# The first block's rows in three expert layers: gathered by products with tables of ones, in one program with the routing

### What is the reference?

```python
x = x + _L0_ffn_ref(_layernorm(x, axis=-1), gate_w, c_fc, fc_bias, c_proj, proj_bias)

def _L0_ffn_ref(...):                       # l0f: 8 experts, 2 choices, 320 slots for each expert
    logits = xt @ gate_w
    top_logits, top_idx = jax.lax.top_k(logits, k)
    ...
    exp_rank = jnp.cumsum(exp_mask.reshape(k * n, E), axis=0) - 1
    ...
    exp_batches = jnp.einsum('nec,nd->ecd', sec_mask, xt)
    h = jnp.einsum('ecd,edh->ech', exp_batches, c_fc) + fc_bias
    h = jax.nn.gelu(h, approximate=False)
    exp_out = jnp.einsum('ech,ehd->ecd', h, c_proj) + proj_bias
    out = jnp.einsum('nec,ecd->nd', cb_weight, exp_out)

def _L2_ffn_ref(x, Wg, W1, b1, W2, b2):     # l2f: every choice is kept
    logits = xt @ Wg.T
    topk_logits, topk_idx = jax.lax.top_k(logits, TOP_K)
    w = jax.nn.softmax(topk_logits, axis=-1)
    ...
    y = jnp.einsum('te,teh->th', gates, o)
```

### What does the change do?

Routing and experts become one program, without the barrier between them. TensorE makes a row of numbers 1 to 128 on every partition by a product of ones with the triangle, and VectorE turns it into names of the first block's slots. From these and the slots VectorE makes, for each of the eight tiles of tokens, a table of ones that says which token goes to which slot of the first block; the product of the tokens with the tables is the first block's rows, already transposed. The other blocks' rows still go through DRAM. The first block's downward products are put ahead of the transposes of the second block's rows. The first block's weights are loaded in four transfers with signals of their own, the second block's ahead of the wait for the scatters. The parameters of later stages are loaded in six shares behind the results of the first six blocks (those of l2f behind its first block). The ternary weights of l0f are made on VectorE after the copy of the second block's rows, and their sums are taken across partitions on TensorE inside the second block's upward products.

```diff
-    RANKS, COUNTS = PS[:, 2048:2176], PS[:, 2560:2688]
+    RANKS, COUNTS, NAMES = PS[:, 2048:2176], PS[:, 2560:2688], PS[:, 3072:3200]
...
+        SLOT_NAMES, ONE_HOT = HT[0][:, 0, :], [HT[1][:, t, :] for t in range(TILES)]
...
+        def first_weights(sp, expert):
+
+            rows, w = stacked(layer + "_experts", expert), WEIGHTS[0]
+            for at, to in ((0, 2048), (4096, 4096 + HB)):
+                sp.dma_start(w[:, at:to], rows[:, at:to]).then_inc(S("first up"), 16)
+            for at, to in ((2048, 4096), (4096 + HB, EXPERT_ROW)):
+                sp.dma_start(w[:, at:to], rows[:, at:to]).then_inc(S("first down"), 16)
...
         with nc.Block(no_gpsimd_drain=True) as block:
             @block.sync
             def _(sp):
                 sp.dma_start(GATE_W[:], dram[layer + "_gate_w"]).then_inc(S("gate_w"), 16)
+                if not capacity:
+                    sp.wait_ge(S("slots"), 1)
+                first_weights(sp, expert_of(sp, 0))
                 side.load(aside)
-                if capacity:
-                    sp.dma_start(WEIGHTS[0], dram[layer + "_experts"][0:P, :]).then_inc(S("weights"), 16)
-                else:
-                    sp.wait_ge(S("slots"), 1)
-                    expert = sp.value_load(EXPERT_OF_BLOCK[0:1, 0:1], min_val=0, max_val=EXPERTS - 1)
-                    sp.dma_start(WEIGHTS[0], stacked(layer + "_experts", expert)).then_inc(S("weights"), 16)
-                for name, at, params in next_params:
-                    sp.dma_start(PARAM[:, at:at + width(params)], dram[name]).then_inc(PARAMS_LOADED, 16)
-                if layer == "l2f":
-                    whole = width(PARAMS_C[:5])
-                    sp.dma_start(PARAM[:, 0:whole], dram["params_c"][:, 0:whole]).then_inc(PARAMS_LOADED, 16)
-                    for half_ in range(2):
-                        sp.dma_start(PARAM[64 * half_:64 * half_ + 64, whole:width(PARAMS_C)],
-                                     dram["params_c"][0:64, whole:width(PARAMS_C)]).then_inc(PARAMS_LOADED, 16)
+                sp.wait_ge(S("y zero"), 1)
+                for u, (at, m) in enumerate(parts):
+                    sp.dma_start(slots_out[at:at + m, :], Y[1][0:m, u, :]).then_inc(S("zeros stored"), 16)
+                expert = expert_of(sp, 1)
+                fetch_up(sp, 1, expert)
+                fetch_down(sp, 1, expert)
                 sp.wait_ge(SCATTERED, 16 * 2 * TILES * turn)
-                for u, (at, n) in enumerate(parts):
-                    sp.dma_start(ROWS[0][0:n, u, :], slots_in[at:at + n, :]).then_inc(S("rows"), 16)
-                sp.wait_ge(S("rows"), 16 * len(parts))
-                sp.wait_ge(S("weights"), 16)
+                fetch_rows(sp, 1)
+                for n in range(blocks):
+                    if n + 2 < blocks:
+                        expert = expert_of(sp, n + 2)
+                        if n:
+                            sp.wait_ge(S("slots turned"), n)
+                        fetch_rows(sp, n + 2)
+                        sp.wait_ge(S("gelu"), (n + 1) * HB)
+                        fetch_up(sp, n + 2, expert)
+                    sp.wait_ge(S("y"), (n + 1) * n_parts)
+                    if n + 2 < blocks:
+                        fetch_down(sp, n + 2, expert)
+                    for u, (at, m) in enumerate(parts):
+                        sp.dma_start(slots_out[(n + 1) * size + at:(n + 1) * size + at + m, :], Y[n % 2][0:m, u, :])\
+                            .then_inc(S(f"y stored {n % 2}"), 16)
+                    for name, at, params in next_params:
+                        share = -(-width(params) // 6)
+                        if n < 6:
+                            cut = slice(n * share, min((n + 1) * share, width(params)))
+                            sp.dma_start(PARAM[:, at + cut.start:at + cut.stop], dram[name][:, cut]).then_inc(PARAMS_LOADED, 16)
+                    if n == 0 and layer == "l2f":
+                        whole = width(PARAMS_C[:5])
+                        sp.dma_start(PARAM[:, 0:whole], dram["params_c"][:, 0:whole]).then_inc(PARAMS_LOADED, 16)
+                        for half_ in range(2):
+                            sp.dma_start(PARAM[64 * half_:64 * half_ + 64, whole:width(PARAMS_C)],
+                                         dram["params_c"][0:64, whole:width(PARAMS_C)]).then_inc(PARAMS_LOADED, 16)
+                sp.wait_ge(S("y stored 0"), 16 * n_parts * ((blocks + 1) // 2))
+                sp.wait_ge(S("y stored 1"), 16 * n_parts * (blocks // 2))
+                sp.wait_ge(S("zeros stored"), 16 * n_parts)
 
             @block.gpsimd
             def _(pool):
...
                 nc.tensor.matmul(RANKS, K["tri"], CHOICE.rearrange("p n e -> p (n e)"), start=True, stop=True)
                 nc.tensor.matmul(COUNTS, K["ones"], CHOICE.rearrange("p n e -> p (n e)"), start=True, stop=True)\
                     .then_inc(S("counts"), 1)
-                side.sizes_tensor(pe)
-                pe.wait_ge(S("rows"), 16 * len(parts))
-                turn_slots(ROWS[0])
+                nc.tensor.matmul(NAMES, K["ones"], K["tri"], start=True, stop=True).then_inc(S("names"), 1)
+                for t in range(TILES):
+                    pe.wait_ge(S("one hot"), t + 1)
+                    for q in range(DC):
+                        last = nc.tensor.matmul(TURNED[q][:, 0:size], XN_ALL[:, t, q * P:(q + 1) * P], ONE_HOT[t],
+                                                start=(t == 0), stop=(t == TILES - 1))
+                last.then_inc(S("first turned"), 1)
...
+                def up(n):
...
+                    else:
+                        pe.wait_ge(S("first up"), 32)
+                        pe.wait_ge(S("first slots"), DC)
+                    for j in range(HB):
+                        k = n * HB + j
...
+                        if n == 1 and j == 5:
+                            side.sizes_tensor(pe)
+                    if n and n + 1 < blocks:
+                        turn_rows(n + 1)
+
+                def turn_rows(n):
+                    pe.wait_ge(S(f"rows {n % 2}"), 16 * n_parts * loads(n))
+                    turn_slots(ROWS[n % 2])
...
+                up(0)
+                down(0)
+                turn_rows(1)
+                for n in range(1, blocks):
+                    up(n)
+                    if n > 1:
+                        down(n - 1)
+                down(blocks - 1)
...
             @block.scalar
...
+                for n in range(blocks):
+                    if n:
+                        act.wait_ge(S(f"w1 {n % 2}"), 32 * loads(n))
+                    else:
+                        act.wait_ge(S("first up"), 32)
...
-                c.go(nc.vector.memset(Y[1], 0.0))
+                nc.vector.memset(Y[1], 0.0).then_inc(S("y zero"), 1)
                 dve.wait_ge(S("logits"), 1)
...
+                dve.wait_ge(S("names"), 1)
+                for at in range(0, size, P):
+                    n = min(P, size - at)
+                    c.go(nc.vector.tensor_scalar(SLOT_NAMES[:, at:at + n], NAMES[:, 0:n], at - 1.0, None, ALU.add))
...
                 nc.vector.tensor_copy(SLOT_TO, SLOT).then_inc(S("slots"), 1)
+                for t in range(TILES):
+                    c.go(nc.vector.tensor_scalar(ONE_HOT[t], SLOT_NAMES, SLOT[:, t:t + 1], None, ALU.is_equal))
+                    c.settle()
+                    nc.vector.scalar_tensor_tensor(ONE_HOT[t], SLOT_NAMES, SLOT[:, TILES + t:TILES + t + 1], ONE_HOT[t],
+                                                   ALU.is_equal, ALU.add).then_inc(S("one hot"), 1)
                 c.do(nc.vector.tensor_tensor(WEIGHT[:], W, KEPT, ALU.mult))
-                side.vector(dve, c)
-                keep_slots(dve, 0, 0)
-        end()
...
-                    if n + 1 < blocks:
-                        pe.wait_ge(S(f"rows {(n + 1) % 2}"), 16 * n_parts * loads(n + 1))
-                        turn_slots(ROWS[(n + 1) % 2])
...
-                up(0)
-                for n in range(1, blocks):
-                    up(n)
-                    down(n - 1)
-                down(blocks - 1)
-
...
-            @block.vector
-            def _(dve):
+                dve.wait_ge(S("first turned"), 1)
+                for q in range(DC):
+                    nc.vector.tensor_copy(SLOTS_T[0][:, q, :], TURNED[q][:, 0:size]).then_inc(S("first slots"), 1)
+
...
+                add_bias(0)
                 turned(1)
+                side.vector(dve, c)
                 for n in range(1, blocks):
                     if n + 1 < blocks:
                         turned(n + 1)
-                    add_bias(n - 1)
+                    if n > 1:
+                        add_bias(n - 1)
                 add_bias(blocks - 1)
         end()
...
         def sizes_tensor(self, pe):
             pe.wait_ge(S("abs"), 2)
             nc.tensor.matmul(PS[:, 3072:3074], K["ones"], ABS[:], start=True, stop=True).then_inc(S("abs sums"), 1)
+            pe.wait_ge(S("sizes read"), 1)
...
```

(112 more changed lines are left out.)

### What does the profiler show before the change?

One profiled execution on the slowest core, in us unless ns is written; L12 is line 12 of the kernel. 1 busy time (PEld: TensorE's weight loads), 2 busy tenths in 40 slices (PEclk: granted clock), 3 DMA queues, 4 the chain that ended last, 5 costly groups with the idle time before them and its releaser, 6 DMA issues. The chain is left out here.

```text
span 1910.0 us, 23535 instructions
## 1 busy us (share of the span) xinstructions
PE 1428.0 (75%) x8677; PEld 1021.4 (53%) x8678; DVE 746.4 (39%) x2590; ACT 540.2 (28%) x1176; POOL 265.3 (14%) x270
## 2 busy tenths in 40 slices
PE   6999998419995489415988999729999836629993
PEld 3567766317773255204665666518877713417672
DVE  7662456640102464895265641120111146720102
ACT  2223764102120235125354531103222113102120
POOL 0001443040003106000222100030000032030003
PEclk9999999759997689756999999959999967859996
DMA  5120000254341310000000000034555330114432
GB/s 220 45 105 4 15 18 1 96 207 150 125 150 58 70 33 1 1 0 34 12 23 24 13 1 0 1 119 165 184 186 176 111 132 1 36 62 145 130 135 77
DMA packets 59651, 146.52 MB, mean 77 GB/s; under 512 B 16181, under 2 KB 40786, under 8 KB 50834
## 3 DMA queue, kind: packets, MB, share of 16 engines
q1 hardware_dynamic: 54930, 132.43, 20.2%
q0 software_dynamic: 4608, 12.59, 2.1%
HBM read 124.09 MB, written 20.89 MB: 76 GB/s over the span
## 5 line engine op out<-in xcount | busy, mean ns | idle before, releaser
L347 PE MATMUL PS<-work 128*128 128x256 f32 (+4 forms) x2312 | 535.4, 392 | 13.7 <-PEq L272 10.9
L347 PEld LDWEIGHTS PS<-work 128*128 128x128 f32 (+2 forms) x2312 | 420.4, 184 | 118.4 <-issue 27.5
L1553 ACT ACTIVATE work<-PS,work 128x256 f32<-128x256 f32 (+2 forms) x248 | 121.6, 490 | 374.9 <-PE PS L347 374.9
L347 PE MATMUL PS<-XNT_all,params 128*128 128x512 f32 (+2 forms) x432 | 175.6, 553 | 7.2 <-DVE work L764 2.4
L1571 DVE TENSOR_TENSOR work<-PS,work 128x256 f32<-128x256 f32 (+2 forms) x78 | 33.0, 423 | 255.0 <-PE PS L347 255.0
L1588 POOL DMA_INDIRECT work<-slots_out,work x48 | 45.5, 948 | 611.5 <-SPq L1584 426.7
L347 PE MATMUL PS<-params,work 128*128 128x256 f32 (+1 forms) x488 | 107.0, 367 | 29.6 <-DVE X L1808 19.6
L1561 DVE COPY work<-PS 128x256 f32<-128x256 f32 (+2 forms) x56 | 22.3, 440 | 253.9 <-PE PS L1285 253.9
L347 PEld LDWEIGHTS PS<-XNT_all,params 128*128 128x128 f32 (+1 forms) x432 | 70.6, 184 | 78.3 <-issue 66.3
L347 PEld LDWEIGHTS PS<-params,work 128*128 128x128 f32 x488 | 82.5, 195 | 47.0 <-issue 32.4
L1285 PE MATMUL PS<-constants,work 128*128 128x128 f32 x156 | 25.3, 285 | 102.7 <-DMA work<-slots_in 102.7
(11 more groups left out here) (369 smaller groups left out, 2078.8 us busy)
## 6 DMA issues: line engine op xcount, KB each, us to landing
work<-l2f_experts SPq DMA_DIRECT2D x28, 1024.0 KB, 5.2
work<-l0f_experts SPq DMA_DIRECT2D x14, 1024.0 KB, 5.2
work<-l3f_experts SPq DMA_DIRECT2D x14, 1024.0 KB, 5.2
slots_out<-work SPq DMA_DIRECT2D x68, 128.0 KB
work<-ctxT SPq DMA_DIRECT2D x16, 512.0 KB, 8.6
work<-slots_in SPq DMA_DIRECT2D x62, 128.0 KB, 2.1
params<-params_e SPq DMA_DIRECT2D x1, 4354.0 KB, 31.2
XN_all<-ctx SPq DMA_DIRECT2D x8, 512.0 KB, 3.3
```

The lines of the kernel that those rows point to most:

```text
L347: last = nc.tensor.matmul(out_, lhsT(i), rhs(i), start=(first and i == 0), stop=(last_ and i == n - 1))
L1553: nc.scalar.activation(HT[n % 2][:, j, :], PS[:, k % 4 * 512:k % 4 * 512 + size], ACT.Gelu, bias=B1[n % 2][:, j:j + 1]).then_inc(S("gelu"), 1)
```

### How long did it take before?

| what | value |
|---|---|
| time, median of 3 runs | 1914.78 us (1911.51 to 1915.05) |
| the profiled execution: its time, its span | 1911.8 us, 1910.0 us |
| busy share of the span: PE, DVE, ACT, POOL | 75%, 39%, 28%, 14% |
| slots final, first upward product of the first block: l2f | 1261.12 us, next section |
| slots final, first upward product of the first block: l3f | 1690.69 us, 1721.03 us |
| granted clock of TensorE, 395 to 432 us and 454 to 599 us (l0f) | 0.50, 0.99 of full speed |
| share of the DMA engines' time, 454 to 599 us (l0f) | 0.36 |
| share of the DMA engines' time, 1300 to 1529 us (l2f) | 0.47 |

### Did it help?

The edit saved 1.5% of the run time.

The kernel with the change takes 1886.26 us (median of 4 runs, 1882.55 to 1888.93) against 1914.91 us for the kernel before: the ratio is 0.9849, with a 95% interval from 0.9822 to 0.9877, so 28.7 us are gained. The range of the prediction began at 1855 and ended at 1882, so the time is outside it, above.

A forecast was written before the change was run, and what follows sets the result against it. TensorE was taken to wait in each expert layer for the first block's rows to go through DRAM; removing this, less what is given back, leaves 15 + 16.5 + 17.5 = 49 us gained: 1866 us, range 1855 to 1882.

The forecast's parts named there:

- The tables and their products: Three expert layers: sixteen products start about 2 us after today's slots, cold, 10.96 us in l0f; upward products then save 2-3 us.
- The wait for the second block's rows: Expert layers: first downward products (about 11 us in l0f, 7 in l2f) cover the fetch; only l2f may wait 1 us.
- The given-back waits: Each expert layer: one wait for the last gelu and one uncovered copy are added, about 2 us.
- The rounding of the ternary weights: l0f, VectorE: some 8 us of rounding stand ahead of the third rows' copy, so TensorE idles some 6 us.
- other side: Slow tables, scatters and late rows let side work and shares starve every block, clock falling; about 1922 us; slower given 0.02.
- The parameter shares: Later stages' parameters, loaded in shares behind block results: claimed to fit into idle transfer time, with no cost in the sum.

### Why was the prediction wrong?

The prediction was 1866 us, 49 us less than before: 15 in l0f, 16.5 in l2f and 17.5 in l3f. The kernel took 1886.26 us, 28.7 us less. What it gains comes from the way of the first block's rows: as products with tables of ones they let the upward products start 11.0 to 12.7 us after the slots instead of 29.7 to 35.0. With only that way put back to DRAM the kernel took 1935.55 us in its one run, 49 us more, and the upward products started 27.1 to 28.4 us after the slots. So some 2.6 to 6.6 us of the earlier start come from the rest of the change and not from the tables. What it lost against the forecast is mainly one thing: in l0f the shares in which the parameters of later stages are loaded stand in SyncE's queue ahead of the rows of a coming block. With only these two swapped, at the same moment and with the same bytes, the kernel took 1863.25 us, 0.9744 of the time before (0.9721 to 0.9767).

- **The tables and their products** were sized about rightly. The forecast had the first upward products start some 14 us after the slots of the kernel before in l0f, and warm; they start 12.7 us after slots that are final 1.0 us later, and take 8.85 us. In l2f and l3f the whole layers became 19.6 and 18.3 us shorter from the first scatter to the first gathering, less 0.9 us each for the product that makes the names of the slots: 18.7 and 17.4 us, where 16.5 and 17.5 were forecast. In l0f, with the rows issued ahead of the shares, it is 204.0 - 190.4 - 1.0 = 12.6 us, where 15 were forecast; the 2.3 us of slower products behind the rounding, below, are nearly all of the difference. That this kernel with rows and shares swapped gains the 49 us of the forecast is in part luck: in its layers the forecast had 2.4 us too many in l0f and 3.0 us too few in l2f and l3f together.
- **The wait for the second block's rows** that the downward products should cover is gone in all three layers; the 1 us that was allowed for in l2f did not come. The cover is worth more than the forecast made of it: with the first downward products in their old place, the shares left where they were, the kernel took 1915.8 us, because TensorE then waited 7.21 us in l2f and 6.39 us in l3f for those rows, and again, in l2f, 5.55 us for the fourth block's.
- **The given-back waits**, for the last gelu and an uncovered copy: forecast 2 us a layer; in l2f they were 0.66 and 0.89 us.
- **The rounding of the ternary weights**: forecast 6 us of idle TensorE; it was 5.74 us, and 2.3 us more because the upward products behind it took 11.15 us instead of 8.85 at a granted clock that had fallen (0.78 from 445 to 458 us). The forecast named such a fall only in its other side and had none of it in the sum.
- **The parameter shares** are the step that failed. The forecast said that they fit into idle transfer time and put them at nothing, and the DMA engines were indeed busy for only 0.36 of the time in l0f's blocks. But that is an average over the block, and the engines' idle time lies at the wrong end of it. In each block SyncE waits until the results are there and then issues weights, stores, share and rows in a burst; the rows are wanted 8.4 us after the results, and before the change they had just landed by then (the transposes waited 0.18 us for them once). A share of 1.25 MB ahead of them takes 3 us at the rate of such a burst (407 to 427 GB/s in its busiest slices), and four times TensorE waited 2.75 to 3.23 us: 12.0 us. Behind each wait the clock was lower (0.88 to 0.93 granted instead of 1.00), so the products took 1.4 to 2.5 us longer, 7.9 us in all, and the transposes 1.5 us. That is 21.4 of the 21.6 us by which l0f, from its first scatter to its first gathering transfer, is longer than with rows and share swapped (212.0 and 190.4 us; 204.0 before the change). The first share cost no wait: the rows behind it were issued at 432.70 and wanted only at 457.03.

That it is the bytes ahead of the rows, and not the issuing or the amount as such, three runs show. With the parameters loaded whole in the routing the kernel took 1863.25 us, and l0f 189.8 us by the same measure. With twelve shares in the same places but of 8 columns each it took 1860.04 us, and the rows landed 3.2 us after their issue; with the full shares behind them they landed after 4.2 us, with the full shares ahead after 6.1 us (counted from the block's results some 7.3, 7.0 and 10.2 us). The Trainium skill's page "DMA: Bandwidth & Descriptors", section "Queues, rings and completion order", states that the transfers that SP issues share one row of rings and that each engine consumes its ring in order; by that rule each engine takes up the share's descriptors ahead of the rows' where the share is issued first, and these three landing times agree.

That the clock falls with the waits is seen in the blocks of l0f: 1.00 without a wait and 0.92 and 0.88 with one; with rows and shares swapped, the waits gone and the DMA engines busier (0.59 against 0.44 to 0.48), it stayed at 1.00. The Trainium skill's page "TensorE: Matmul & The Clock Gate", section "Part 1: The HAM clock gate", states that the throttled state is the default and activity releases it; the trace agrees.

The forecast's strongest other side did name shares that starve the blocks, but as a case in which everything goes wrong at once, at 1922 us, and gave it little weight. The trace of the kernel before held the sign against "fits". In l2f too, TensorE waited for rows in the experts' program, 12.9 us in 12 places, 2.1 us at most (total, times, longest):

```profile
PE PS L1285 <- DMA work<-slots_in: 12.9, 12, 2.1
```

So in most blocks the rows were the last to come, and what is put ahead of rows that come just in time finds no slack.

Open is the stretch from l0f's gathering to l2f's first scatter, 5 us longer in the profiled execution after than before (668.1 and 663.1 us). In the kernels of the experiments, which run the same work there but for the name product in one of them, it took 662.7 to 666.8 us.

### What carries over to other kernels?

A transfer that is hidden "in idle time" has to be placed by the order of its queue: look for the transfer behind it that lands just in time (the one wait of 0.18 us in l0f's blocks before the change was no slack, it was the mark of none) and issue the bulk behind that one; the order alone was worth some 20 us here (0.9849 and 0.9744 of the time before). When a late start is taken away from the first step of a pipeline, the second step's inputs become the next late thing: something that is ready must be found to cover them, or the gain moves on to the next wait (7.21 us in l2f here). Gathering a first block by products with tables of ones pays where the way through DRAM takes longer (in l0f the first upward products started 11.6 us after the first scatter, and 27.4 us after it with the rows by DRAM in the otherwise changed kernel).

### What was not expected of the hardware?

In l0f, 12.0 us of waits cost TensorE another 7.9 us of slower products, about two thirds as much again: behind waits of 2.83 to 3.23 us the 19.58 us of products took 21.01 to 21.94 us. And the products with the tables ran beside VectorE's making of the tables and GpSimd's scatters with little harm to either: the two operations of a table took 0.38 and 0.55 us, and the sixteen scatters of l0f were issued in 20.7 us (396.33 to 417.00), against 20.1 us in the kernel that makes no tables. The kernel before took 24.1 us for them, because three of its scatters took 2.22 to 2.34 us instead of about 1; all three began while VectorE was at the rounding of the ternary weights (399.94 to 407.60), which the change takes away from there.
